# Layer 2's grouped attention: row sums by ScalarE, scaling by GpSimd, values made with features on partitions

## What was changed

The bias step now makes the negated scores, VectorE takes the row minimum of them, and ScalarE takes the exponential in four pieces of 128 columns, with scale -1 and the minimum as the bias; each piece also adds up its rows. VectorE takes the reciprocal of these sums one step later, and GpSimd multiplies the unit's tile by it. TensorE turns the unit one step later than before (k-3), and multiplies with the values so that the features lie on partitions: the values are now the stationary operand and the turned weights stream through. VectorE copies the result out of two alternating banks, and it goes straight into the output projection. Gone are VectorE's subtraction and scaling, the 65th column, TensorE's turn back and ScalarE's copy of it. The tiles of scores go from four to six. GpSimd takes one step of the following stage's normalisation within its new loop.

```diff
@@ -2323,17 +2323,17 @@
         gu, dn = (NE + 1) * 2 * FI, (NE + 1) * 3 * FI
         carve_late, carve_a = region(arena, [11296]), region(arena, [6176])
         b2 = dict(kT=[carve(KG, BANK) for _ in range(2)], qT=[carve(QG, BANK) for _ in range(2)],
-                  v=[carve_late(PER * 4, DH + 1) for _ in range(2)], a=[carve_a(BANK) for _ in range(4)],
-                  p=[carve_late(BANK) for _ in range(3)], oo=[carve_late(2 * P) for _ in range(2)],
-                  oT=[carve_late(2 * P) for _ in range(2)], rs=[carve_late(4) for _ in range(2)],
-                  mx=[carve_late(4) for _ in range(8)])
+                  v=[carve_late(PER * 4, DH) for _ in range(2)], a=[carve_a(BANK) for _ in range(6)],
+                  p=[carve_late(BANK) for _ in range(3)],
+                  oT=[carve_late(2 * P) for _ in range(2)], mn=[carve_late(4) for _ in range(8)],
+                  sm=[carve_late(4) for _ in range(8)], rs=[carve_late(4) for _ in range(4)])
...
-            ("v_edge", 1), ("scored", 2 * UNITS), ("masked", 2 * UNITS), ("lowered", 2 * UNITS), ("exped", 2 * UNITS),
-            ("probs_turned", 2 * UNITS), ("probs", 2 * UNITS), ("valued", 2 * UNITS), ("weighed", 2 * UNITS),
-            ("heads_back", 2 * UNITS), ("oT", 2 * UNITS), ("projected", 2 * UNITS))}
+            ("scored", 2 * UNITS), ("masked", 2 * UNITS), ("lowest", 2 * UNITS), ("exped", 2 * UNITS),
+            ("inverse", 2 * UNITS), ("over_sum", 2 * UNITS), ("probs_turned", 2 * UNITS), ("probs", 2 * UNITS),
+            ("valued", 2 * UNITS), ("oT", 2 * UNITS), ("projected", 2 * UNITS))}
         FIRST_BANKS = ((6, 2, 3, 0, 4, 5, 6, 2), (4, 6, 5, 2, 3, 4, 6, 5))
 
         def last_first(i, bank, part=8):
@@ -2398,8 +2398,6 @@
                             pe.wait_ge(*m.out(32 * i - 1))
                         if part == 1:
                             pe.wait_ge(*g["oT"](U0))
-                        if part == 2:
-                            pe.wait_ge(*g["weighed"](U0))
                         if part == 4:
                             pe.wait_ge(*g["probs"](U0))
                     project_part(i, 0, part)
@@ -2412,7 +2410,7 @@
                         layer2_cross_ahead_pe(pe, step)
                     k = step - 5
                     if k >= 0:
-                        gg, u, r = k // GU, k // 2 % PER, k % 2
+                        u, r, gg = k // 2 % PER, k % 2, k // GU
                         pe.wait_ge(*g["oT"](U0 + k + 1))
                         for j in range(2):
@@ -2421,35 +2419,28 @@
                         o.then_inc(g["projected"].sem, 1)
                     k = step - 4
                     if 0 <= k < UNITS:
-                        pe.wait_ge(*g["weighed"](U0 + k + 1))
-                        if k >= 1:
-                            pe.wait_ge(*g["oT"](U0 + k))
-                        else:
-                            pe.wait_ge(*m.out(last_first(i, 6)))
-                        for j in range(2):
-                            o = pe.transpose(banks[6][:, j * P:(j + 1) * P], b2["oo"][k % 2][:, j * P:(j + 1) * P],
-                                             ident[:, :])
-                        o.then_inc(g["heads_back"].sem, 1)
-                    k = step - 3
-                    if 0 <= k < UNITS:
+
                         gg, u, r = k // GU, k // 2 % PER, k % 2
                         pe.wait_ge(*g["probs"](U0 + k + 1))
-                        pe.wait_ge(*(g["weighed"](U0 + k) if k else m.out(last_first(i, 5))))
+                        pe.wait_ge(*(g["oT"](U0 + k - 1) if k >= 2 else m.out(last_first(i, 5 + k))))
                         if k % GU == 0:
                             pe.wait_ge(*m.out(32 * i + 8 * gg + 6))
                             pe.wait_ge(*m.out(32 * i + 8 * gg + 7))
-                        for hh in range(4):
-                            h = 4 * u + 2 * (hh // 2) + r
-                            o = pe.matmul(banks[5][:, hh * 65:hh * 65 + 65], b2["p"][(U0 + k) % 3][:, hh * P:(hh + 1) * P],
-                                          b2["v"][gg % 2][:, h, :], start=True, stop=True)
+                        for j in range(2):
+                            for t in range(2):
+                                o = pe.matmul(banks[5 + k % 2][64 * t:64 * t + 64, j * P:(j + 1) * P],
+                                              b2["v"][gg % 2][:, 4 * u + 2 * j + r, :],
+                                              b2["p"][(U0 + k) % 3][:, (2 * j + t) * P:(2 * j + t + 1) * P], start=True,
+                                              stop=True)
                         o.then_inc(g["valued"].sem, 1)
-                    k = step - 2
+                    k = step - 3
                     if 0 <= k < UNITS:
-                        pe.wait_ge(*g["exped"](U0 + k + 1))
+
+                        pe.wait_ge(*g["over_sum"](U0 + k + 1))
                         pe.wait_ge(*(g["probs"](U0 + k - 1) if k >= 2 else m.out(last_first(i, 2 + k))))
                         for j in range(4):
                             o = pe.transpose(banks[2 + k % 2][:, j * P:(j + 1) * P],
-                                             b2["a"][k % 4][:, j * P:(j + 1) * P], ident[:, :])
+                                             b2["a"][(U0 + k) % 6][:, j * P:(j + 1) * P], ident[:, :])
                         o.then_inc(g["probs_turned"].sem, 1)
                     k = step
                     if k >= UNITS:
...
@@ -2504,13 +2494,7 @@
                 for step in range(UNITS + 5):
                     if i == 1:
                         layer2_cross_ahead_act(act, step)
-                    k = step - 4
-                    if 0 <= k < UNITS:
-                        act.wait_ge(*g["heads_back"](U0 + k + 1))
-                        if U0 + k >= 2:
-                            act.wait_ge(*g["projected"](U0 + k - 1))
-                        act.activation(b2["oT"][k % 2], banks[6][:, 0:2 * P], ACT.Copy).then_inc(g["oT"].sem, 1)
-                    k = step - 2
+                    k = step - 3
                     if 0 <= k < UNITS:
                         act.wait_ge(*g["probs_turned"](U0 + k + 1))
                         if U0 + k >= 3:
@@ -2518,22 +2502,30 @@
                         act.activation(b2["p"][(U0 + k) % 3], banks[2 + k % 2][:, :], ACT.Copy).then_inc(g["probs"].sem, 1)
                     k = step
                     if k < UNITS:
-                        act.wait_ge(*g["lowered"](U0 + k + 1))
-                        act.activation(b2["a"][k % 4], b2["a"][k % 4], ACT.Exp).then_inc(g["exped"].sem, 1)
+                        n = U0 + k
+                        act.wait_ge(*g["lowest"](n + 1))
+                        for j in range(4):
+                            tile = b2["a"][n % 6][:, j * P:(j + 1) * P]
+                            o = act.activation(tile, tile, ACT.Exp, bias=b2["mn"][n % 8][:, j:j + 1], scale=-1.0,
+                                               accum_out=b2["sm"][n % 8][:, j:j + 1])
+                        o.then_inc(g["exped"].sem, 1)
                         if k // GU + 1 < GROUPS:
                             project_part_out(act, "A", i, k // GU + 1, k % GU)
 
         def layer2_attention_pool(pool):
-            for n, v in enumerate(b2["v"]):
-                o = pool.memset(v[:, :, DH:DH + 1], 1.0)
-                if n:
-                    o.then_inc(b2g["v_edge"].sem, 1)
+            g = b2g
             rstd_pool(pool, "L2_attn", 1)
+            for n in range(2 * UNITS):
+
+                pool.wait_ge(*g["inverse"](n + 1))
+                tile = b2["a"][n % 6].rearrange("p (j t) -> p j t", t=P)
+                pool.tensor_tensor(tile, tile, bc(b2["rs"][n % 4], 2, P), ALU.mult).then_inc(g["over_sum"].sem, 1)
+                if n == UNITS + 4:
+                    rstd_pool(pool, "L2_xattn", 0)
 
         def layer2_attention_dve(dve):
             g = b2g
             stats_dve(dve, "L2_attn", 1)
-            dve.wait_ge(*g["v_edge"](1))
             dve.wait_ge(*biases(8))
             for i in range(2):
                 U0 = UNITS * i
@@ -2544,33 +2536,34 @@
                 for step in range(UNITS + 5):
                     if i == 1:
                         layer2_cross_ahead_dve(dve, step)
-                    k = step - 3
+                    k = step - 1
                     if 0 <= k < UNITS:
-                        rs, oo = b2["rs"][k % 2], b2["oo"][k % 2]
-                        o3 = banks[5][:, 0:260].rearrange("p (h c) -> p h c", c=65)
+                        n = U0 + k
+                        dve.wait_ge(*g["exped"](n + 1))
+                        if n >= 4:
+                            dve.wait_ge(*g["over_sum"](n - 3))
+                        dve.reciprocal(b2["rs"][n % 4], b2["sm"][n % 8]).then_inc(g["inverse"].sem, 1)
+                    k = step - 4
+                    if 0 <= k < UNITS:
                         dve.wait_ge(*g["valued"](U0 + k + 1))
```

(32 more changed lines are left out.)

## What the kernel has to compute

```python
# x: (8 sequences, 128 tokens, 128 features); h: normalised x
q, k, v = split(h @ W_qkv)                 # 32 x 64, 16 x 64, 16 x 64
s = q @ k.T / sqrt(64) + alibi + causal    # per sequence and query head: 128 x 128
p = softmax(s)                             # along the keys
x = x + (p @ v).reshape(tokens, 2048) @ W_out
```

## Baseline

| what | before |
|---|---|
| median time | 1342.89 us |
| the profiled execution: its own time, its span | 1337.31 us, 1335.5 us |
| whole span: TensorE, VectorE, ScalarE, GpSimd busy | 78%, 62%, 46%, 20% |
| layer 2's attention, 64 units | 683.4 us (first bias added) to about 930 us |
| 740 to 780 us (groups with projections): TensorE, VectorE, ScalarE, GpSimd busy of 40.00 us | 37.50, 30.91, 17.79, 0.00 us |
| 780 to 803 us (last group of the first half): the same, of 23.00 us | 19.57, 16.39, 9.71, 0.00 us |
| granted TensorE clock in both stretches | 1.00 |
| one unit on VectorE (mean of one): bias, maximum, subtraction, reciprocal, scaling | 0.686, 0.686, 0.692, 0.182, 0.425 us |
| one unit on ScalarE: exponential, copy of the turned weights, copy of the turned-back heads | 0.631, 0.597, 0.371 us |

### Its profile

The page is one execution under the profiler, slowest core; times in us unless marked ns, Lnnn a source line. Parts: engine busy times, 40 slices in busy tenths (PEclk is TensorE's granted clock), DMA queues, the critical chain, the costliest instruction groups (busy, mean ns, idle before and its releaser), DMA issues. The chain is left out here.

```text
span 1335.5 us, 22222 instructions
## 1 busy us (share of the span) xinstructions
PE 1042.0 (78%) x8349; PEld 804.9 (60%) x8349; DVE 823.3 (62%) x1934; ACT 613.9 (46%) x1304; POOL 271.1 (20%) x378
## 2 busy tenths in 40 slices
PE   6267775965876668789989988998589971787998
PEld 4234443544873356679967775777357860456898
DVE  4889985862226457642367776776676766864322
ACT  1178884742545436545434443444212223762443
POOL 2264532834113135200000000000320021111000
PEclk9688898986888868899999999999789995887999
DMA  7200000005353000010000000000202000000000
GB/s 246 73 1 1 1 1 16 2 1 173 96 152 137 1 1 2 25 72 1 1 1 1 2 0 1 1 1 1 107 24 103 1 1 0 1 1 1 1 1 17
DMA packets 31978, 42.47 MB, mean 32 GB/s; under 512 B 7592, under 2 KB 25633, under 8 KB 30593
## 3 DMA queue, kind: packets, MB, share of 16 engines
q1 hardware_dynamic: 30848, 38.95, 8.9%
q0 software_dynamic: 1024, 2.10, 0.5%
HBM read 35.54 MB, written 5.51 MB: 31 GB/s over the span
## 5 line engine op out<-in xcount | busy, mean ns | idle before, releaser
L293 POOL TENSOR_TENSOR norm_rstd<-norm_std,minus_half 128x4 f32<-128x4 f32 x24 | 25.5, 1061 | 569.8 <-DVE norm_std L288 569.7
L1287 ACT ACTIVATE arena<-bank,w_L_ffn_b1T 128x512 f32<-128x512 f32 x128 | 86.8, 689 | 100.2 <-PE bank L1229 99.8
L1264 PEld LDWEIGHTS bank<-bufB,arena 128*128 128x128 f32 x1024 | 118.7, 192 | 2.2
L1264 PE MATMUL bank<-bufB,arena 128*128 128x128 f32 x1024 | 119.5, 275 | 0.0
L1324 DVE SCALAR_TENSOR_TENSOR x<-bank,gate_c,x 128x128 f32<-128x128 f32 x128 | 36.1, 345 | 115.6 <-PE bank L1264 115.3
L545 ACT ACTIVATE arena<-arena 128x128 f32<-128x128 f32 x256 | 80.5, 396 | 42.7 <-DVE arena L553 42.6
L2522 ACT ACTIVATE arena<-arena 128x512 f32<-128x512 f32 x64 | 40.4, 631 | 123.5 <-DVE arena L2573 123.5
L1229 PE MATMUL bank<-x_high,w_low 128*128 128x512 f32 x200 | 86.2, 431 | 9.7 <-DVE w_low L1238 7.1
L1229 PE MATMUL bank<-x_low,w_high 128*128 128x512 f32 x200 | 80.7, 404 | 0.0
L1229 PE MATMUL bank<-x_high,w_high 128*128 128x512 f32 x200 | 80.7, 404 | 0.0
L2443 PE MATMUL bank<-arena 128*128 128x65 f32 x512 | 64.5, 269 | 0.0
(11 more groups left out here) (492 smaller groups left out, 2613.5 us busy)
## 6 DMA issues: line engine op xcount, KB each, us to landing
bufB<-in_L_ffn_w SPq DMA_DIRECT2D x28, 256.0 KB
bufA<-in_L_ffn_w SPq DMA_DIRECT2D x2, 2048.0 KB, 9.9
bufB<-in_L_ffn_W SPq DMA_DIRECT2D x2, 2048.0 KB
bufB<-in_L_ffn_w SPq DMA_DIRECT2D x2, 2048.0 KB
bufA<-in_L_ffn_Wgu SPq DMA_DIRECT2D x1, 2304.0 KB, 8.4
bufA<-in_L_attn_Wqkv SPq DMA_DIRECT2D x1, 2048.0 KB, 8.8
rows<-blank SPq DMA_DIRECT2D x2, 960.0 KB, 6.9
results<-arena SPq DMA_DIRECT2D x6, 256.0 KB
```

Of the source, the lines that this page charges most:

```text
L1264: i = pe.matmul(bank[:, j * P:(j + 1) * P], h[:, f, j * P:(j + 1) * P], w2[:, u * FF + f * P:u * FF + (f + 1) * P], start=f == 0, stop=f = ...
L1287: act.activation(m["h"][k % 2][:, f, :], banks[f][:, :], ACT.Gelu, bias=b1[:, c:c + 1]).then_inc(g["hidden"].sem, 1)
```

## Timing with the edit

The kernel needs nearly the same time, 0.4% more.

The kernel took 1346.87 us (median of 21 runs, 1343.18 to 1352.86) against 1341.23 us before (21 runs, 1334.01 to 1346.09). The ratio is 1.004, with a 95% interval of 1.0024 to 1.0055, so the change costs about 5.6 us. The profiled execution took 1344.9 us over a span of 1343.0 us.

The account below looks back on a forecast made before the run. The prediction took a closed loop of VectorE and ScalarE, 3.85 us a unit, to bound all 64 units: losses of 4 us with projections and 10 us in the last groups, so 1343 + 14 = 1357 us, range 1331 to 1376 us.

Parts of the forecast that it names:

- The engines form a closed loop: VectorE's reciprocal of unit k-1, ahead of unit k's bias step, waits for ScalarE's exponentials, which wait for VectorE's minimum.
- The length of the loop, 3.85 us a unit: VectorE and ScalarE loop: 2.05 us without the exponentials, then four exponentials with row sums at about 1.8 us.
- the part without exponentials at 2.05 us: In the loop: reciprocal 0.2, copy of the values 0.35, bias step 0.72, minimum 0.72, signals 0.06 us.
- The row sum's 0.1 to 0.15 us: Estimated price of each row sum on ScalarE, raising four exponentials from 1.28 to about 1.8 us.
- 48 units with projections at 3.85 instead of 3.77 us lose 4 us: Groups with projections: the loop's 3.85 us a unit replaces the former 3.77 us, a loss of 4 us.
- perhaps 3.5 us a unit: TensorE in groups with projections: without two turning matmuls, about 0.2 us of issue, it could run down to this pace.
- 16 units of the last groups at 3.85 instead of 3.23 us lose 10 us: Last group of each half: the loop's 3.85 us a unit replaces the former 3.23 us, a loss of 10 us.
- Filling and draining about even: Ends of the unit pipeline: a step deeper in the turn but fewer stations after it, so about even.
- The other side that I named: Loop 3.4 us, TensorE sets 3.5 us: 48 units win 13 us, 16 lose 4, 1334 us; chance of faster 0.28.
- VectorE slowed by GpSimd beside it: Where to look if the time exceeded the range's upper end, 1376 us: GpSimd working beside VectorE slows it.

## Review

### Why the prediction had the direction and the cause, but not the size

The main cause of the loss is the closed loop of VectorE and ScalarE that the change makes in program order. VectorE takes the reciprocal of unit k-1 ahead of the bias step of unit k, so it waits for that unit's exponentials, and these wait for VectorE's minimum. Its period is 3.54 us a unit in the trace, where the last groups took 3.23 us a unit before. With the reciprocal moved one step later alone, and all work kept, the kernel took 1334.8 us, 0.5% under the kernel before (1341.01 us beside it), where the change took 1346.87 us, 0.4% over it; the stage became 14.0 us shorter. So the parts of the change win about 6 us once the loop is open, and the loop takes that and 5.6 us more.

A second coupling cost about as much, but it kept a win away rather than making the loss. With all copies of the projections of groups 2 to 4 on VectorE, and the loop still closed, the kernel took 1334.92 us. That gain lies mainly in the groups with projections, which the change alone had left at their old pace.

The prediction forecast a loss of 14 us: 4 in the 48 units with projections, 10 in the 16 units of the last groups. The steps of this sum that failed are the length of the loop and the belief that it set the pace of every unit.

- **"The engines form a closed loop": right.** VectorE waited 91.6 us in the stage for the exponentials, and ScalarE 90.8 us for the minimum; with the reciprocal one step later VectorE's wait fell from 68.8 to 0.4 us between 700 and 900 us.
- **The length of the loop, 3.85 us a unit: 0.3 us too long, the first failure.** I put the part without exponentials at 2.05 us; it took 1.86 us (3.54 less 1.68). I had used the reciprocal's and the copy's durations, 0.2 and 0.35 us; the next instruction starts after 0.10 and 0.32 us. The minimum and the signals, 0.78 us in my sum, took 0.72; the 0.06 us for signals had no row behind it. The exponentials took 1.68, not 1.8 us. The row sum's 0.1 to 0.15 us had no row behind it either; without the sums the four exponentials took 1.28 us, so a sum costs 0.10 us, the lower end of that guess.
- **"48 units with projections at 3.85 instead of 3.77 us lose 4 us": wrong, the second failure.** They took 3.75 us (measured from unit 8 to 24 of each half). It was also not the loop that held them: with the loop opened they stayed at 3.75 us, and with all copies of the projections on VectorE they went to 3.54 us. Another chain of 7.5 us for two units held them: scores, bias, minimum, exponentials, ScalarE's copy of a projected part behind them, TensorE's next part, output projection, values and turn, and the next scores. I had priced TensorE at "perhaps 3.5 us a unit" by its load and missed this coupling. That load is lower still, 6.45 us for two units by the starts of its instructions: I had counted the turn back that goes, 0.21 us, and not the product with the values, which fell from 0.84 to 0.59 us. The relief of TensorE was real and was eaten by its wait for that copy (0.98 us in every second unit).
- **"16 units of the last groups at 3.85 instead of 3.23 us lose 10 us": right in kind, too large by the loop's length.** 3.54 instead of 3.23 us is 5 us. In the trace the 14 distances between bias steps that belong to the last groups lost 6.3 us; 0.7 us of these are one score product of 16 matmuls that took 2.08 instead of 1.16 us at a lower granted clock.
- **"Filling and draining about even": wrong for the draining.** From the last bias step of a half to the copy of its finished result the two halves took 3.1 us more together; the filling was even over both. With the reciprocal later 2.1 of these 3.1 us came back. How much of an end is the loop and how much the clock wasn't separated.
- **The other side that I named** (row sums almost free, the exponentials 1.35 us, the loop 3.4 us, TensorE at 3.5 us setting the pace, 1334 us) comes near the time of the kernel without row sums, 1329.21 us, but in part by luck. There the exponentials took 1.28 us and the loop 3.16 us; the groups with projections ran at 3.56 us, held by ScalarE's copy and not by TensorE's load.
- **VectorE slowed by GpSimd beside it**, my reason for a time beyond the upper end, didn't happen: VectorE's bias step and minimum took 684 and 686 ns, as before.

With the measured terms the same sum gives 48 x -0.02 + 16 x 0.31 = 4 us, near the 5.6 us of the medians. Its largest omission, the 3.1 us of the two ends, would bring it to 7 us; the profiled stage lost 8.8 us. The difference between that and the medians stays open.

### What to carry to other kernels

When a change moves an operation to another engine, follow the order in each engine's program, not only the loads: if engine A waits for B's result of unit k-1 before it begins unit k, and B waits for A, the period is the sum of both, however idle each is. Taking such a result one step later keeps a tile in flight longer and removes the sum. Count a loop from start to start of neighbours, and look for a second chain just under it: here the copy of a projection, queued behind a longer exponential, held the 48 of 64 units with projections, at a pace that looked unchanged (3.75 us a unit after 3.77).

### What the runs showed of the hardware

A row sum beside an activation is an instruction of its own on ScalarE, ACTIVATION_READ_ACCUMULATOR, recorded with 187 ns; without the sums four exponentials of 128 columns took 1.18 us till ScalarE's next instruction, with them 1.56 us, so a sum cost about 0.1 us.

The values with features on partitions, 64 columns of weights for each product and the two heads of a pair on the two halves of the partitions, took 0.59 us from their start to that of the next matmul (757.00 to 757.59), for eight matmuls of 128 columns; before, eight of 65 columns took 0.84 us (755.79 to 756.63). The Trainium skill, "TensorE: Matmul & The Clock Gate", Part 3, says that small matmuls placed on different tiles of the array run concurrently in it, and that the start partition of the output picks the column tile. The shorter time agrees, but no run here tells this from the shorter load of 64 columns.

The granted clock fell in the changed kernel where it hadn't before. The stretches from 790 to 810 us, before and then changed (us; busy us and instructions of PE, PEld, DVE, ACT, POOL; granted clock, DMA share, GB/s):

```profile
790.00:795.00 5.00, 4.93 (x50) 4.41 (x49) 3.78 (x8) 1.40 (x4) 0.00 (x0) 1.00 0.00 0
795.00:800.00 5.00, 3.67 (x31) 3.44 (x32) 3.06 (x7) 3.16 (x7) 0.00 (x0) 1.00 0.00 0
800.00:805.00 5.00, 4.20 (x31) 3.35 (x30) 1.27 (x5) 1.36 (x3) 0.00 (x0) 1.00 0.01 3
805.00:810.00 5.00, 4.31 (x10) 2.01 (x11) 1.33 (x2) 1.17 (x2) 0.00 (x0) 1.00 0.01 2
```

```profile
790.00:795.00 5.00, 3.35 (x28) 2.50 (x29) 1.79 (x4) 3.59 (x17) 1.04 (x1) 0.88 0.00 0
795.00:800.00 5.00, 3.56 (x29) 2.75 (x27) 2.45 (x7) 2.76 (x12) 1.35 (x2) 0.78 0.00 0
800.00:805.00 5.00, 3.35 (x28) 2.58 (x28) 1.72 (x4) 2.13 (x9) 1.77 (x2) 0.90 0.02 5
805.00:810.00 5.00, 4.85 (x36) 3.55 (x32) 0.92 (x3) 1.19 (x2) 0.00 (x0) 0.76 0.00 0
```

Before, the clock was 1.00 (2.4 GHz) in all four; after, the means of 0.76 to 0.90 are stretches partly at 1.2 GHz. The first slow matmuls are these, behind a wait of TensorE of 1.65 us (the same operations took 0.66 and 1.16 us at full clock):

```profile
792.20 0.71 PE L2417 MATMUL bank<-arena 128*128 128x128 f32 x4 [1.65 <-DVE arena L2551]
...
793.43 0.82 PE L2442 MATMUL bank<-ident,arena 128*128 128x128 f32 x4
...
794.19 2.08 PE L2460 MATMUL bank<-arena 64*128 64x128 f32 x16
```

From 783 to 796 us TensorE was busy 9.14 us at a mean clock of 0.91 in the changed kernel, and 10.00 us at 1.00 with the reciprocal one step later. It isn't a matter of that busy time alone. In the changed kernel's own second half TensorE was busy 6.69 of the 10 us from 925 to 935 us, with the same waits of 1.65 us, and the clock stayed at 1.00; it fell to 0.71 in the 5 us behind. With all copies of the projections of groups 2 to 4 on VectorE, TensorE was busy 9.17 us from 783 to 796 us, also at 1.00; behind another wait of 1.65 us its clock was 0.66 from 905 to 910 us, and from 925 to 935 us it was 0.83. So a wait that idles TensorE can be followed by a lower clock, and so cost a second time, and not every time; which idle time brings it on isn't shown here.

GpSimd's scaling of a 128x512 tile beside VectorE took 1041 ns and left VectorE's bias step and minimum at 684 and 686 ns (686 and 686 ns before).
